# High-part products issued ahead of the wait for the low part, in three TensorE stages of a two-layer cross-attention kernel

## The chip, the core and the metric

One core of a Trainium2 chip runs the whole kernel in one launch. The metric is the device time of the execution in microseconds (us). TensorE multiplies, VectorE (DVE), ScalarE (ACT) and GpSimd (POOL) work on tiles, SyncE (SP) issues the DMAs.

## The reference, cut to what matters

Two attention layers run one after the other on x (4 batches, 1024 rows, 512 features) with a context of 64 rows per batch.

```
h   = tanh(concat[x, softmax(x ctx^T) ctx] W + b) + x          # layer 0
Q   = h Wq^T + bq;  K = ctx Wk^T + bk;  V = ctx Wv^T + bv      # layer 1, 16 heads of 32
A   = softmax(Q K^T / sqrt(32)) V
out = layernorm(h + A Wo^T + bo) * gamma + beta
```

## The kernel before, in words

The 4096 rows are cut into eight blocks of 512 rows, two per batch. A block has four tiles of 128 rows, and the 512 features are four chunks of 128 partitions. Activations lie with features on the partitions, so that a product has 128 features of the weights against 512 rows of the block.

Every operand of a product is held as two fp32r parts: the high part (HI) is a rounded copy of the fp32 value, the low part (LO) is the value less its high part. A product of two such operands is three matmuls into one bank: HI with HI, HI with LO, LO with HI. `split_products` (L408) issues the three in this order for each chunk of the sum. For the weights, which are split once, both parts are long there. For a fresh operand, the high part is made by ScalarE and the low part by VectorE (or GpSimd) right behind it, each with a semaphore of its own:

- h, the operand of the query products: `h_split` of ScalarE (L755 to L757, semaphore `h_hi`), low part by GpSimd for chunks 0 to 2 (L1337 to L1340, `h_lo`) and by VectorE for chunk 3 (L998 to L1001, `h_lo_last`);
- the transposed probabilities, the operand of the attended products: `probs_T_hi` of ScalarE (L780 to L784, `pT_hi`), low part by VectorE (L1058 to L1062, `pT_lo`); in the last block L865 and L1166;
- the attended values, the operand of the output products: `attended_hi` of ScalarE (L786 to L788, `att_hi`), low part by VectorE (L1007 to L1009 with the helper at L990, `att_lo`); in the last block L869 and L1172 (`att7_hi`, `att7_lo`), by halves of 256 rows.

The order of the work is written out by hand for each engine. `run_steps` (L239) runs step 0, then a loop of two iterations with two steps each, then steps 5 and 6. Step c overlaps two blocks: TensorE (`step`, L571 to L611) does layer 0's projection (`layer0_proj`, products with x at L481, with the context at L489 and L490) and the queries of block c + 1, the scores and the transposes of the probabilities (`probs_T`, L527) of block c between them, then the attended products of block c (`attend`, L536, four chunks), layer 0's scores of block c + 2 (L437, and their transposes at L458) and the output products of block c (`output`, L560, four tiles) between the scores of the next block. `queries` (L496) is called with two chunks at a time for the first two and with one for the others. `finish` (L614 to L681) does what is left of block 6 and all of block 7, with the attended products in two halves (`attend7`, L623) and an output of its own for each tile (`output7`, L634, and `output7_last`, L642).

Softmax of a tile goes from TensorE's scores to VectorE (maximum L1038, subtraction L1045), ScalarE (exp L778), VectorE (sum L1054), GpSimd (normalising, L1345) and back to TensorE's transposes (L533). VectorE's layer 0 softmax starts at L1014 behind TensorE's L458.

Ahead of each of the three stages TensorE waits for the low part alone, since it is made after the high part: L500 and L502 for queries, L538 for attended products (all 512 rows at once, ahead of chunk 0), L565 for output products (tile 0 only, chunk by chunk), L625 and L637 in the last block.

Of the kernel before, what the change touches and what calls it, by code (L numbers as in the profile page):

```python
# [31 lines left out]
P = 128  # L32
BATCHES, SEQ, KEYS, D, HEADS = 4, 1024, 64, 512, 16
HEAD_DIM = D // HEADS
CHUNKS = D // P
# [9 lines left out]
PER_BLOCK = 16  # L45
PART = PER_BLOCK // 4
HI, LO = 0, 1
# [40 lines left out]
def build(nc, xT, ctxT, w1, w2, wqT, wkT, wvT, woT, cols, rows, out):  # L88
# [7 lines left out]
    with ExitStack() as stack:  # L96
# [310 lines left out]
        def _(pe):  # L407
            def split_products(out_ap, stat, mov, ks, first, last):  # L408

                for k in ks:  # L410
                    for j, (a, b) in enumerate(((HI, HI), (HI, LO), (LO, HI))):
                        mm = pe.matmul(out_ap, stat(a, k), mov(b, k), start=first and k == ks[0] and j == 0,  # L412
                                       stop=last and k == ks[-1] and j == 2)
                return mm
# [81 lines left out]
            def queries(st, d, chunks, h_chunks):  # L496

                for k in h_chunks:
                    if k < CHUNKS - 1:
                        pe.wait_ge(h_lo, st.at(d, PART * (k + 1)))  # L500
                    else:
                        pe.wait_ge(h_lo_last, st.at(d, PER_BLOCK))  # L502
                    for c in chunks:

                        if c >= 2 and k == 0:
                            pe.wait_ge(tanh_done, st.at(d, PART * (c + 1)))
                        mm = split_products(q_ps[c], lambda l, k: wq_s[:, l, k, c * P:(c + 1) * P],
                                            lambda l, k: act_s[:, l, k, :], [k], k == 0, k == CHUNKS - 1)
                        if k == CHUNKS - 1:
                            mm.then_inc(q_proj, PART)  # L510

# [23 lines left out]

            def attend(st, c):  # L536
                if c == 0:
                    pe.wait_ge(pT_lo, st.at(0, PER_BLOCK))  # L538
                    pe.wait_ge(v_in, 16 * 4 * (st.batch(0) + 1))

                if c >= 2 or st.last_but_one:
                    pe.wait_ge(q_lo, st.at(1, PART * (c + 1)))
                banks = att6_ps if st.last_but_one else att_ps
                for a in range(2):
                    mm = split_products(banks[c], lambda l, k: v_bd[:, l, c, a, :], lambda l, k: pT_s[:, l, 2 * c + a, :],
                                        [0], a == 0, a == 1)
                mm.then_inc(av, PART)

            def output_bank_free(st, t):
# [10 lines left out]
            def output(st, t, ks=ks):  # L560
                if ks[0] == 0:
                    output_bank_free(st, t)
                for k in ks:
                    if t == 0:
                        pe.wait_ge(att_lo, st.at(0, PART * (k + 1)))  # L565
                    mm = split_products(out_ps[t % 2], lambda l, k: act_s[:, l, k, t * P:(t + 1) * P],
                                        lambda l, k: wo_s[:, l, k, :], [k], k == 0, k == CHUNKS - 1)
                if ks[-1] == CHUNKS - 1:
                    mm.then_inc(out_proj, PART)

# [43 lines left out]
            def finish(st):  # L614
                def probs7_T(t):
                    pe.wait_ge(p_norm, st.at(1, PART * (t + 1)))
                    if t >= 1:
                        pe.wait_ge(pT_lo, st.at(1, PART * t))
                    for j in range(PAIRS):
                        mm = pe.transpose(pT_ps[:, j * P:(j + 1) * P], s[:, t % S_BUFS, j * P:(j + 1) * P], ident[:, :])  # L620
                    mm.then_inc(pT_done, PART)

                def attend7(half):  # L623

                    pe.wait_ge(pT_lo, st.at(1, 2 * PART * (half + 1)))  # L625
                    pe.wait_ge(v_in, 16 * 4 * (st.batch(1) + 1))
                    cols = slice(half * HALF, (half + 1) * HALF)
                    for c in range(CHUNKS):
                        for a in range(2):
                            mm = split_products(att7_ps[half][c], lambda l, k: v_bd[:, l, c, a, :],  # L630
                                                lambda l, k: pT_s[:, l, 2 * c + a, cols], [0], a == 0, a == 1)
                        mm.then_inc(av7, 1)

                def output7(t):  # L634
                    for k in ks:
                        if t % 2 == 0:
                            pe.wait_ge(att7_lo, CHUNKS * (t // 2) + k + 1)  # L637
                        mm = split_products(out7_ps[t], lambda l, k: act_s[:, l, k, t * P:(t + 1) * P],
                                            lambda l, k: wo_s[:, l, k, :], [k], k == 0, k == CHUNKS - 1)
                    mm.then_inc(out_proj, PART)  # L640

                def output7_last():  # L642

                    for half, bank in enumerate(out7_last_ps):
                        cols = slice(half * HALF, (half + 1) * HALF)
                        for k in ks:
                            mm = split_products(bank, lambda l, k: act_s[:, l, k, 3 * P:], lambda l, k: wo_s[:, l, k, cols],
                                                [k], k == 0, k == CHUNKS - 1)
                        mm.then_inc(out_proj, PART // 2)

                attend(st, 0)
                attend(st, 1)
                pe.wait_ge(q_lo, st.at(1, PER_BLOCK))
                pe.wait_ge(k_in, 16 * GROUP * (st.batch(1) + 1))
                score_products(st, 1, 0, scores7_ps[0])
                attend(st, 2)
                attend(st, 3)
                output(st, 0)
                pe.wait_ge(att_lo, st.at(0, PER_BLOCK))
                score_products(st, 1, 1, scores7_ps[1])  # L660
                output(st, 1)
                probs7_T(0)
                pe.wait_ge(shift_step, 2)
                score_products(st, 1, 2, scores7_ps[2])
                output(st, 2)
                pe.wait_ge(exp_done, st.at(1, 2 * PART))
                score_products(st, 1, 3, scores7_ps[3])
                probs7_T(1)
                output(st, 3)
                pe.wait_ge(shift_step, 6)  # L670
                attend7(0)
                probs7_T(2)
                pe.wait_ge(r_sum, st.at(0, 3 * PART))
                output7(0)
                probs7_T(3)
                output7(1)
                pe.wait_ge(shift_step, 8)
                attend7(1)
                pe.wait_ge(r_sum, st.at(0, 4 * PART))
                output7(2)  # L680
                output7_last()  # L681

# [824 lines left out]
```

## Time and profile before

| | us |
|---|---|
| median of 3 runs | 466.23 |
| lowest and highest run | 466.17, 466.54 |
| profiled execution, its own time | 466.49 |
| span of that execution, first to last instruction | 464.7 |
| TensorE busy with matmuls in the span | 449.8 |
| VectorE busy | 364.9 |
| ScalarE busy | 240.0 |
| GpSimd busy | 232.2 |

Busy times are of the profiled execution. PE is TensorE's matmuls, PEld its weight loads, which run beside matmuls. A matmul's end is modelled and overlaps the next one's start, so that the distance of two starts tells what a matmul takes of TensorE's time, and its own length does not. Times in the trace count from the start of the span.

### The profile page before, as it was taken

Reading aid. Unit: us, or ns where it says so; the run is one execution under the profiler, and the core shown is the slowest. Engines: PE = TensorE matmul, PEld = TensorE weight load, DVE = VectorE, ACT = ScalarE, POOL = GpSimd, SP = SyncE. Lnnn points to the kernel's source line nnn. Section 1 sums busy time; section 2 is a strip of 40 time slices with the busy share of each in tenths; the row PEclk is TensorE's granted clock in tenths of the full one; section 3 lists DMA queues with packets and bytes.
Section 4 is the critical chain, followed back from the end, with each engine's and each line's share of the span. In section 5 each row is a group of like instructions: output and inputs, shape, how many; then the busy total and the mean of one; then the engine's idle time right before and its main releaser. Section 6 shows DMA issues by size and latency. Waiting matters only on the chain.

```text
span 464.7 us, 7324 instructions
## 1 busy us (share of the span) xinstructions
PE 449.8 (97%) x2340; PEld 376.5 (81%) x2340; DVE 364.9 (79%) x524; ACT 240.0 (52%) x385; POOL 232.2 (50%) x236
## 2 busy tenths in 40 slices
PE   8999999999999999999999999999999999999990
PEld 7888887788878888788887888878887888888880
DVE  4885797779885897669886798668886798788987
ACT  5674646822477226942468135851469225755540
POOL 2031066411668246681568428681458517653585
PEclk9999999999999999999999999999999999999996
DMA  7999147540042530525033450526024350047013
GB/s 258 352 294 229 23 107 166 181 82 12 2 135 69 139 89 26 175 69 140 0 89 115 110 116 0 158 90 158 1 50 155 98 106 2 23 142 199 1 45 136
DMA packets 58268, 50.44 MB, mean 109 GB/s; under 512 B 23680, under 2 KB 40832, under 8 KB 58240
## 3 DMA queue, kind: packets, MB, share of 16 engines
q1 hardware_dynamic: 58240, 50.09, 38.5%
q8 instruction: 14, 0.23, 0.2%
q14 instruction: 14, 0.11, 0.1%
HBM read 28.58 MB, written 20.97 MB: 107 GB/s over the span
## 4 chain that ended last, share of the span: by engine, by line
PE 85%; DVE 6%; issue 3%; ACT 2%; DMA 1%; POOL 1%; SPq 1%; DVEq 0%; ACTq 0%; POOLq 0%
PE acc L412 31%; PE out_ps L412 28%; PE sc_ps L412 14%; PE pT_ps L533 4%; PE pT_ps L447 3%; PE acc L489 2%; PE acc L490 2%; DMA hf<-w 1%; DVE pT_s L1061 1%; ACT pT_s L784 1%; PE pT_ps L412 1%; DVE xf L1223 1%; PE pT_ps L458 1%; PE pT_ps L620 1%; DVE hf L996 1%
## 5 line engine op out<-in xcount | busy, mean ns | idle before, releaser
L1345 POOL TENSOR_TENSOR s<-s,rden 128x1024 f32<-128x1024 f32 x28 | 58.1, 2076 | 127.2 <-DVE rden L1056 127.2
L412 PE MATMUL acc<-x_s,w_s 128*128 128x512 f32 x384 | 96.1, 398 | 0.0
L412 PE MATMUL out_ps<-wo_s,act_s 128*128 128x512 f32 x360 | 91.4, 399 | 0.2
L412 PEld LDWEIGHTS acc<-x_s,w_s 128*128 128x128 f32 x384 | 70.4, 188 | 15.3
L412 PEld LDWEIGHTS out_ps<-wo_s,act_s 128*128 128x128 f32 x360 | 65.5, 188 | 14.4 <-DVE act_s L990 0.8
L778 ACT ACTIVATE s<-s 128x1024 f32<-128x1024 f32 x28 | 29.7, 1062 | 75.1 <-DVE s L1045 75.1
L412 PEld LDWEIGHTS sc_ps<-k_bd,q_s 128*128 128x128 f32 x360 | 46.8, 190 | 2.9 <-DVE q_s L990 0.3
L412 PE MATMUL out_ps<-act_s,wq_s 128*128 128x512 f32 x192 | 48.2, 399 | 0.3 <-DVE act_s L1000 0.3
L412 PE MATMUL sc_ps<-k_bd,q_s 128*128 128x256 f32 x360 | 48.0, 283 | 0.0
L412 PE MATMUL acc<-act_s,wq_s 128*128 128x512 f32 x192 | 47.9, 399 | 0.0
L1368 POOL TENSOR_TENSOR r<-r,bcast 128x512 f32<-128x512 f32 x28 | 36.0, 1287 | 20.8 <-ACT r L800 20.8
L1061 DVE TENSOR_TENSOR pT_s<-pT_ps,pT_s 128x1024 fp32r<-128x1024 f32 x28 | 33.8, 1206 | 13.7 <-ACT pT_s L784 13.7
L412 PEld LDWEIGHTS out_ps<-act_s,wq_s 128*128 128x128 f32 x192 | 35.4, 188 | 8.9 <-DVE act_s L1000 0.9
L412 PEld LDWEIGHTS acc<-act_s,wq_s 128*128 128x128 f32 x192 | 35.5, 188 | 8.2
L1339 POOL TENSOR_TENSOR act_s<-hf,act_s 128x512 fp32r<-128x512 f32 x24 | 31.3, 1304 | 16.3 <-ACT act_s L757 16.3
L1370 POOL TENSOR_TENSOR r<-r,bcast 128x512 f32<-128x512 f32 x28 | 36.7, 1311 | 4.0
L996 DVE TENSOR_TENSOR hf<-hf,xf 128x512 f32<-128x512 f32 x32 | 31.1, 971 | 9.7 <-ACT hf L753 9.7
L784 ACT CAST pT_s<-pT_ps 128x1024 fp32r<-128x1024 f32 x28 | 28.2, 1008 | 18.4 <-PE pT_ps L533 18.4
L1335 POOL TENSOR_TENSOR x_s<-xf,x_s 128x512 fp32r<-128x512 f32 x24 | 30.3, 1293 | 14.0 <-ACT x_s L747 14.0
L1045 DVE TENSOR_TENSOR s<-sc_ps,mx 128x1024 f32<-128x1024 f32 x28 | 34.3, 1225 | 1.0
L757 ACT CAST act_s<-hf 128x512 fp32r<-128x512 f32 x32 | 19.8, 620 | 29.1 <-DVE hf L996 28.9
L1054 DVE TENSOR_REDUCE den<-s 128x16 f32<-128x1024 f32 x28 | 33.7, 1203 | 0.4 <-issue 0.4
(167 smaller groups left out, 760.7 us busy)
## 6 DMA issues: line engine op xcount, KB each, us to landing
h_scr<-h_turn SPq DMA_DIRECT2D x32, 256.0 KB, 4.9
r<-h_scr SPq DMA_DIRECT2D x28, 256.0 KB, 2.7
out<-r SPq DMA_DIRECT2D x28, 256.0 KB, 2.0
xf<-xT SPq DMA_DIRECT2D x6, 1024.0 KB, 5.6
xf<-xT SPq DMA_DIRECT2D x8, 256.0 KB, 5.0
cw_b<-cw_scr SPq DMA_DIRECT2D x6, 256.0 KB, 3.9
hf<-w SPq DMA_DIRECT2D x4, 256.0 KB, 4.4
h_turn<-wkT SPq DMA_DIRECT2D x4, 256.0 KB, 6.1
```

The source lines that it names most:

```text
L412: mm = pe.matmul(out_ap, stat(a, k), mov(b, k), start=first and k == ks[0] and j == 0, stop=last and k == ks[-1] and j == 2)
L778: act.activation(s[:, t % S_BUFS, :], s[:, t % S_BUFS, :], ACT.Exp, scale=SCALE).then_inc(exp_done, PART)
L784: act.copy(pT_s[:, HI, :, t * P:(t + 1) * P], pT_ps[:, :].rearrange("p (j n) -> p j n", j=PAIRS)).then_inc(pT_hi, PART)
L996: dve.tensor_tensor(h, h, xf[:, c, :], ALU.add).then_inc(h_sum, PART)
L1045: dve.tensor_tensor(by_head(s[:, t % S_BUFS, :]), by_head(sc_ps[:, :]), mx[:, t, :].unsqueeze(2).to_broadcast((P, HEADS, KEYS)), ALU.subtr ...
L1054: dve.tensor_reduce(den[:, t, :], by_head(s[:, t % S_BUFS, :]), AX_X, ALU.add).then_inc(softmax_step, SUM - SUB)
L1061: dve.tensor_tensor(pT_s[:, LO, :, t * P:(t + 1) * P], pT_ps[:, :].rearrange("p (j n) -> p j n", j=PAIRS), hi, ALU.subtract).then_inc(pT_l ...
L1335: pool.tensor_tensor(x_s[:, LO, c, :], xf[:, c, :], x_s[:, HI, c, :].bitcast(F32), ALU.subtract).then_inc(x_lo, PART)
L1339: pool.tensor_tensor(act_s[:, LO, c, :], hf[:, c, :], act_s[:, HI, c, :].bitcast(F32), ALU.subtract).then_inc(h_lo, PART if c < CHUNKS - 2 ...
L1345: pool.tensor_tensor(p, p, rden[:, t, :].unsqueeze(2).to_broadcast((P, HEADS, KEYS)), ALU.mult).then_inc(p_norm, PART)
L1368: pool.tensor_tensor(r[:, t, :], r[:, t, :], bcast[:, 0, :], ALU.mult).then_inc(y_step, PART // 2)
L1370: pool.tensor_tensor(r[:, t, :], r[:, t, :], bcast[:, 1, :], ALU.add).then_inc(y_step, PART // 2)
```

## The change

In `queries`, `attend` and `attend7` TensorE waits for the high part of the fresh operand first, issues the two products that need only that part (HI and LO of the weights with HI of the operand), then waits for the low part and issues the third product (HI of the weights with LO of the operand). In `queries` the first two products of all chunks of a call go ahead of the wait, and the third products of all of them follow. In `attend` and `attend7` only chunk 0 has the wait between; the order of the six products of a chunk is the new one for all four chunks. In `output` and `output7` the order of the three matmuls stays (there the fresh operand is the stationary one), and the wait for the low part moves behind the second of them. `output7_last` and the projections are as before, and no other engine's program is touched.

```diff
--- before.py
+++ after.py
@@ -496,16 +496,19 @@
             def queries(st, d, chunks, h_chunks):
 
                 for k in h_chunks:
+                    pe.wait_ge(h_hi, st.at(d, PART * (k + 1)))
+                    for c in chunks:
+
+                        if c >= 2 and k == 0:
+                            pe.wait_ge(tanh_done, st.at(d, PART * (c + 1)))
+                        for l in (HI, LO):
+                            pe.matmul(q_ps[c], wq_s[:, l, k, c * P:(c + 1) * P], act_s[:, HI, k, :], start=k == 0 and l == HI, stop=False)
                     if k < CHUNKS - 1:
                         pe.wait_ge(h_lo, st.at(d, PART * (k + 1)))
                     else:
                         pe.wait_ge(h_lo_last, st.at(d, PER_BLOCK))
                     for c in chunks:
-
-                        if c >= 2 and k == 0:
-                            pe.wait_ge(tanh_done, st.at(d, PART * (c + 1)))
-                        mm = split_products(q_ps[c], lambda l, k: wq_s[:, l, k, c * P:(c + 1) * P],
-                                            lambda l, k: act_s[:, l, k, :], [k], k == 0, k == CHUNKS - 1)
+                        mm = pe.matmul(q_ps[c], wq_s[:, HI, k, c * P:(c + 1) * P], act_s[:, LO, k, :], start=False, stop=k == CHUNKS - 1)
                         if k == CHUNKS - 1:
                             mm.then_inc(q_proj, PART)
 
@@ -535,15 +538,19 @@
 
             def attend(st, c):
                 if c == 0:
-                    pe.wait_ge(pT_lo, st.at(0, PER_BLOCK))
+                    pe.wait_ge(pT_hi, st.at(0, PER_BLOCK))
                     pe.wait_ge(v_in, 16 * 4 * (st.batch(0) + 1))
 
                 if c >= 2 or st.last_but_one:
                     pe.wait_ge(q_lo, st.at(1, PART * (c + 1)))
-                banks = att6_ps if st.last_but_one else att_ps
+                bank = (att6_ps if st.last_but_one else att_ps)[c]
                 for a in range(2):
-                    mm = split_products(banks[c], lambda l, k: v_bd[:, l, c, a, :], lambda l, k: pT_s[:, l, 2 * c + a, :],
-                                        [0], a == 0, a == 1)
+                    for l in (HI, LO):
+                        pe.matmul(bank, v_bd[:, l, c, a, :], pT_s[:, HI, 2 * c + a, :], start=a == 0 and l == HI, stop=False)
+                if c == 0:
+                    pe.wait_ge(pT_lo, st.at(0, PER_BLOCK))
+                for a in range(2):
+                    mm = pe.matmul(bank, v_bd[:, HI, c, a, :], pT_s[:, LO, 2 * c + a, :], start=False, stop=a == 1)
                 mm.then_inc(av, PART)
 
             def output_bank_free(st, t):
@@ -562,9 +569,12 @@
                     output_bank_free(st, t)
                 for k in ks:
                     if t == 0:
+                        pe.wait_ge(att_hi, st.at(0, PART * (k + 1)))
+                    for l in (HI, LO):
+                        pe.matmul(out_ps[t % 2], act_s[:, HI, k, t * P:(t + 1) * P], wo_s[:, l, k, :], start=k == 0 and l == HI, stop=False)
+                    if t == 0:
                         pe.wait_ge(att_lo, st.at(0, PART * (k + 1)))
-                    mm = split_products(out_ps[t % 2], lambda l, k: act_s[:, l, k, t * P:(t + 1) * P],
-                                        lambda l, k: wo_s[:, l, k, :], [k], k == 0, k == CHUNKS - 1)
+                    mm = pe.matmul(out_ps[t % 2], act_s[:, LO, k, t * P:(t + 1) * P], wo_s[:, HI, k, :], start=False, stop=k == CHUNKS - 1)
                 if ks[-1] == CHUNKS - 1:
                     mm.then_inc(out_proj, PART)
 
@@ -622,21 +632,29 @@
 
                 def attend7(half):
 
-                    pe.wait_ge(pT_lo, st.at(1, 2 * PART * (half + 1)))
+                    pe.wait_ge(pT_hi, st.at(1, 2 * PART * (half + 1)))
                     pe.wait_ge(v_in, 16 * 4 * (st.batch(1) + 1))
                     cols = slice(half * HALF, (half + 1) * HALF)
                     for c in range(CHUNKS):
                         for a in range(2):
-                            mm = split_products(att7_ps[half][c], lambda l, k: v_bd[:, l, c, a, :],
-                                                lambda l, k: pT_s[:, l, 2 * c + a, cols], [0], a == 0, a == 1)
+                            for l in (HI, LO):
+                                pe.matmul(att7_ps[half][c], v_bd[:, l, c, a, :], pT_s[:, HI, 2 * c + a, cols], start=a == 0 and l == HI,
+                                          stop=False)
+                        if c == 0:
+                            pe.wait_ge(pT_lo, st.at(1, 2 * PART * (half + 1)))
+                        for a in range(2):
+                            mm = pe.matmul(att7_ps[half][c], v_bd[:, HI, c, a, :], pT_s[:, LO, 2 * c + a, cols], start=False, stop=a == 1)
                         mm.then_inc(av7, 1)
 
                 def output7(t):
                     for k in ks:
                         if t % 2 == 0:
+                            pe.wait_ge(att7_hi, CHUNKS * (t // 2) + k + 1)
+                        for l in (HI, LO):
+                            pe.matmul(out7_ps[t], act_s[:, HI, k, t * P:(t + 1) * P], wo_s[:, l, k, :], start=k == 0 and l == HI, stop=False)
+                        if t % 2 == 0:
                             pe.wait_ge(att7_lo, CHUNKS * (t // 2) + k + 1)
-                        mm = split_products(out7_ps[t], lambda l, k: act_s[:, l, k, t * P:(t + 1) * P],
-                                            lambda l, k: wo_s[:, l, k, :], [k], k == 0, k == CHUNKS - 1)
+                        mm = pe.matmul(out7_ps[t], act_s[:, LO, k, t * P:(t + 1) * P], wo_s[:, HI, k, :], start=False, stop=k == CHUNKS - 1)
                     mm.then_inc(out_proj, PART)
 
                 def output7_last():
```

## Rows read from the trace of the kernel before

**Rows 1.** The page, parts 1 (busy us, share of span, instructions) and 4 (chain).

```profile
PE 449.8 (97%) x2340; PEld 376.5 (81%) x2340; DVE 364.9 (79%) x524; ACT 240.0 (52%) x385; POOL 232.2 (50%) x236
...
PE 85%; DVE 6%; issue 3%; ACT 2%; DMA 1%; POOL 1%; SPq 1%; DVEq 0%; ACTq 0%; POOLq 0%
```

**Rows 2.** Waits of the weight loads: us in total, times, longest us.

```profile
PEld sc_ps L412 <- DVE pT_s L1061: 1.6, 3, 0.5
PEld pT_ps L533 <- POOL s L1345: 1.2, 3, 0.6
...
PEld out_ps L412 <- DVE act_s L1000: 0.9, 2, 0.8
PEld out_ps L412 <- DVE act_s L990: 0.8, 2, 0.5
...
PEld out_ps L412 <- DVE pT_s L1061: 0.5, 1, 0.5
...
PEld pT_ps L620 <- POOL s L1406: 0.5, 1, 0.5
```

**Rows 3.** Timeline of TensorE, 193 to 203 us: start, us, what.

```profile
193.35 3.06 PE L412 MATMUL acc<-act_s,wq_s 128*128 128x512 f32 x12
196.49 3.03 PE L412 MATMUL sc_ps<-pT_s,v_bd 128*128 128x512 f32 x12
```

**Rows 4.** Timeline of TensorE, the same place one step later.

```profile
246.90 3.04 PE L412 MATMUL acc<-act_s,wq_s 128*128 128x512 f32 x12
249.78 2.94 PE L412 MATMUL sc_ps<-pT_s,v_bd 128*128 128x512 f32 x12
```

**Rows 5.** Timeline of TensorE, the same place one step earlier.

```profile
140.25 3.04 PE L412 MATMUL acc<-act_s,wq_s 128*128 128x512 f32 x12
143.32 3.03 PE L412 MATMUL sc_ps<-pT_s,v_bd 128*128 128x512 f32 x12
```

**Rows 6.** Timeline of ScalarE and VectorE ahead of rows 3's second row.

```profile
194.11 1.00 ACT L784 CAST pT_s<-pT_ps 128x1024 fp32r<-128x1024 f32 x1
...
195.21 1.23 DVE L1061 TENSOR_TENSOR pT_s<-pT_ps,pT_s 128x1024 fp32r<-128x1024 f32 x1 [0.85 <-ACT pT_s L784]
```

**Rows 7.** Chain of waits in time, 140 to 200 us: start, us, what.

```profile
146.35 2.72 PE acc L412 x12
...
168.78 0.23 PE acc L490
...
170.43 2.80 PE acc L412 x12
...
189.91 2.82 PE acc L412 x12
```

**Rows 8.** Timeline of TensorE and VectorE, queries of step 0.

```profile
80.25 1.64 PE L412 MATMUL out_ps<-act_s,wq_s 128*128 128x512 f32 x6
...
81.48 0.69 DVE L1000 TENSOR_TENSOR act_s<-hf,act_s 128x512 fp32r<-128x512 f32 x1 [0.81 <-ACT act_s L757]
...
82.23 1.66 PE L412 MATMUL out_ps<-act_s,wq_s 128*128 128x512 f32 x6 [0.34 <-DVE act_s L1000]
...
83.73 2.96 PE L412 MATMUL acc<-act_s,wq_s 128*128 128x512 f32 x12
```

**Rows 9.** Timeline of TensorE, end of the last block.

```profile
444.40 3.03 PE L412 MATMUL acc<-pT_s,v_bd 128*128 128x256 f32 x24
447.54 3.16 PE L412 MATMUL out_ps<-wo_s,act_s 128*128 128x512 f32 x12
450.53 1.59 PE L412 MATMUL sc_ps<-wo_s,act_s 128*128 128x256 f32 x12
```

**Rows 10.** Timeline of GpSimd, TensorE and VectorE, 190 to 206 us.

```profile
190.31 1.91 POOL L1345 TENSOR_TENSOR s<-s,rden 128x1024 f32<-128x1024 f32 x1
...
192.56 1.04 PE L533 MATMUL pT_ps<-ident,s 128*128 128x128 f32 x8
...
205.93 0.69 DVE L1014 TENSOR_REDUCE s<-pT_ps 128x256 f32<-128x512 f32 x1 [0.83 <-PE pT_ps L458]
```

## The prediction

> **What bounds the kernel now.** I read the page first, then the table of waits, then the timeline of TensorE alone around each wait, and last the chain of waits for the price of undisturbed groups. TensorE is busy 97% of the span, 85% of the chain that ended last lies on it [rows 1], and the reader should see from this that only time in which TensorE stands still at a wait that the change loosens can be won; what the other engines do matters only where they hold TensorE up. The table of waits shows few such places [rows 2]: four times the weight load of the attended products waited about half a microsecond for the low part of the transposed probabilities (three on the bank sc_ps, one on out_ps), twice the weight load of query products waited for the low part of the last chunk of h (0.8 us and 0.1), and twice (both in the last block) the output products waited for the low part of the attended values. The other rows of the table, such as the transposes' waits for GpSimd, have releasers that the change doesn't touch.
>
> **Attended products.** What one stop costs is the difference between a block with it and a block without. With it, the twelve query products ahead and the attended products start 3.14 us apart (196.49 - 193.35), and the twelve attended products show 3.03 us [rows 3]. Without it, the same two starts are 2.88 us apart and the twelve show 2.94 [rows 4]. So a stop costs 0.26 of idle time and 0.09 of refilling, 0.35 us. One block has a smaller one, 3.07 apart and 3.03 long [rows 5]: 0.19 + 0.09 = 0.28. The other two of the seven blocks have none that I can see. Four at 0.35 and one at 0.28 make **1.68 us**.
>
> Does the stop go? ScalarE's copy of the high part ends at 195.11, VectorE's subtraction for the low part runs from 195.21 to 196.44 [rows 6]. TensorE could start at 193.35 + 2.88 = 196.23, so the high part is 1.1 us early. The four products on it take 4 x 0.233 (2.80 per twelve [rows 7]) = 0.93 us, until 197.16; the low part, at 196.44, is then 0.7 us early. What is queued behind the new wait for it is two products, then the rest of the block; ScalarE's copy of attended chunk 0 waits for those two, and they end as early as the sixth product did. The stop is gone, not moved.
>
> **Query products.** The stop of 0.8 is in the first step: six products start at 80.25, the next six at 82.23, the following twelve at 83.73 [rows 8]. 3.48 us stand where twelve such products after transposes take 2.88 [rows 4]: **0.60 us**. VectorE's subtraction for chunk 3 starts at 81.48, released by ScalarE's copy of the high part, and ends at 82.17 [rows 8]. TensorE would come to chunk 3 at 82.23 - 0.5 = 81.7; the high part is there, and four products on it last until 82.6, when the low part is there too. The margin for the high part is only some 0.2 us, so this term can lose a little.
>
> **Output products.** Their order does not change, only the wait slides from ahead of the first to ahead of the third product of a chunk. In the seven blocks ahead of the last no output product waits for a low part: 0. In the last block the table has two such stops, 0.8 us together [rows 2]. The first, in tile 0, gives nothing: behind these products come transposes that wait 0.5 us for GpSimd's normalising (L620, L1406 [rows 2]), which hangs on ScalarE's and VectorE's work and not on the output products; TensorE would merely stand there longer. The second, in tile 2, does count. A group that follows without a stop starts 0.16 us ahead of the modelled end of the one before (246.90 + 3.04 against 249.78 [rows 4]); 444.40 + 3.03 less 0.16 is 447.27, and the output products start at 447.54, 0.27 late, and take 2.99 us (450.53 - 447.54 [rows 9]) where twelve take 2.80 [rows 7]. That is 0.27 + 0.19 = **0.46 us**; VectorE's residual sum for that tile waits for these products and starts the end of the kernel. If the refilling at the third chunk stays, 0.36 is left.
>
> **What is added.** 145 waits: 12 per block in seven blocks and 16 in the set-up for queries, 7 and 28 for attended and output products, 10 in the last block. Each is due long after its semaphore rose. Price: query groups, which hold a wait every third product today, take 2.82 us per twelve (the row at 189.91), projection groups without any 2.80 (the one at 170.43) [rows 7]; so -0.005 to 0.005 us each at the most, within 0.7 us in all. I take 0, as 0.02 is less than groups of one kind differ by. No DMA and no instruction of SP's, GpSimd's, ScalarE's or VectorE's queue is added or moved.
>
> **The new order.** 384 query and 216 attended products are issued so that the two with the same moving operand follow each other, where before the two with the same weights did. Nothing in the trace runs in just that order for long; nearest is the pair at the end of each projection, of which the second (L490) puts other weights on the same moving operand: 0.23 us, as a product of the groups beside it [rows 7]. So 0. The bounds are the fastest and slowest groups, 2.72 (attended products, at 146.35) and 2.82 per twelve [rows 7]: 32 query groups could gain 0.10 each, -3.2 us, and 14 full and 2 double half-wide attended groups lose 0.10 each, +1.6 us.
>
> Here a rule speaks against the change. The rows show one weight load for every matmul, 2340 and 2340 [rows 1], the repeated weights of the old order included, so there is no saved load that a new order could lose. The Trainium skill (TensorE: Matmul & The Clock Gate, Step-by-step: what each phase is for) says that weights typically stay put over many matmuls, so that one loads them once and multiplies repeatedly. By that rule the old order would save a load per triple and the new one would not; by the rows the sum stays as it is.
>
> **What is late next.** Softmax of the next tiles could take the place of the removed wait: GpSimd's normalising of tile 3 ends at 192.22, and the transposes that need it start at 192.56 [rows 10], 0.34 us of slack, as much as one stop. But that chain starts anew in every block behind TensorE: VectorE stands idle 0.83 us for TensorE's transposes of layer 0's scores, ahead of L1014 [rows 10], shortly after the attended products. So it moves ahead with TensorE, and the gains of the blocks add up.
>
> **Sum.** 1.68 + 0.60 + 0.46 = 2.74 us. The profiled execution took 466.49 us (span 464.7, 1.8 around it), 0.26 over the median of the runs, 466.23. 466.49 - 2.74 = 463.75; for the median, 466.23 - 2.74 = **463.5 us**, 0.6% faster.
>
> **Rivals.**
> *The softmax chain becomes the bound.* If VectorE and GpSimd do not move ahead with TensorE, TensorE can lead by the slack of 0.34 us once, and keeps the 0.46 at the end: 466.23 - 0.80 = 465.4. For it: three times the transposes already waited for GpSimd's L1345, 0.6 us at the longest [rows 2]. Against it: the 0.83 us idle. 10%.
> *The order of weights counts.* 200 times the same weights follow themselves today. If that is cheaper, by 0.235 - 0.227 = 0.008 us at most (a product of the slowest against one of the fastest groups [rows 7]), 1.6 us go: 465.1, at the edge of what can be told. 2340 loads for 2340 matmuls speak against it. 5%. The rule above, of weights loaded once, is the one that would make it so.
> *The order helps.* If query groups fall to the 2.72 of attended ones, 3.2 us more: 460.3. Nothing but the spread of the groups speaks for it. 4%.
> *Every added wait stops the weight loads from running ahead* and costs the refill seen behind a stop, 0.09 us: 145 x 0.09 = 13 us, 476.5. It decides from 2.74 / 145 = 0.019 us a wait; the query groups' 0.005 speak against it, but there the wait follows three products and now two come between. Slower, 5%.
> *The change doesn't do what it says*, as the wait for the low part holds up the products ahead of it in the queue as well: 466.2. Today's queue runs up to a waiting load without a gap (query groups, [rows 7]), which speaks against it. 4%.
>
> **How the numbers follow.** The forecast has 72%. A measurement of this kernel can tell about 0.2%, 0.9 us. Faster by more: the forecast, the helping order, half of the order of weights and a fourth of the first rival, 0.81; within: the rest of those two and the last, 0.14; slower: 0.05. The range takes 463.5 with the added waits at 0.7 and part of the attended loss at the top, and to the first rival's 465.4; below, about half of the query groups' bound: 461.9 to 465.5.
>
> **What the profile after would show.** The rows of VectorE L1061 and L1000 are gone from TensorE's waits, and the starts of query and attended products stand 2.88 apart in every block; the wait of L620 for GpSimd near 440 is longer by about 0.3; the last output products start right behind the attended ones; groups stay at 2.72 to 2.82. Wrong it is if the waits on GpSimd's normalising (L1345) grow from block to block, if query groups leave 2.80, or if a wait for a low part shows up two or four products later.

## The result, and the profile after

The changed kernel takes 465.32 us (median of 12 runs, 464.98 to 467.84) where the kernel before takes 466.48 on the same chip: ratio 0.998, 95% interval 0.9973 to 0.9987. That is 1.16 us won, where 2.74 were forecast. The profiled execution took 465.04 us, its span 463.2.

The page after, parts 1 and 4, beside [rows 1]:

```profile
PE 448.2 (97%) x2340; PEld 376.3 (81%) x2340; DVE 367.5 (79%) x524; ACT 239.1 (52%) x385; POOL 232.3 (50%) x236
...
PE 89%; DVE 5%; issue 1%; DMA 1%; POOL 1%; ACT 1%; SPq 1%; DVEq 0%; POOLq 0%; ACTq 0%
```

The one number that should make a reader stop is VectorE's: the same 524 instructions, 2.6 us more busy time (364.9 before). Some operation got longer, and none of its own was touched. One line alone, the subtraction of layer 0's row maxima, grew from 4.5 to 6.0 us for its eight operations.

The waits of the weight loads after (us in total, times, longest us), beside [rows 2]:

```profile
PEld sc_ps L412 <- DVE s L1063: 1.7, 4, 0.5
...
PEld pT_ps L536 <- POOL s L1363: 1.3, 3, 0.7
...
PEld pT_ps L630 <- POOL s L1424: 0.8, 1, 0.8
PEld out_ps L574 <- DVE r L1098: 0.7, 3, 0.2
```

The rows for the low part of the probabilities and of h are gone; of those for the attended values one is left, 0.2 us of a weight load (L657). In their place stand two that were not there: the scores of tile 1 wait for VectorE's subtraction of tile 0 (L1063, which empties their bank), and the output products of tile 2 for its residual sum of tile 0 (L1098). (Lines of VectorE, ScalarE and GpSimd are 18 higher than before.)

TensorE's timeline after, at the places of [rows 8], [rows 3] and [rows 9], and the new stop:

```profile
79.96 1.18 PE L505 MATMUL out_ps<-act_s,wq_s 128*128 128x512 f32 x4
...
82.85 0.63 PE L505 MATMUL acc<-act_s,wq_s 128*128 128x512 f32 x2
...
192.36 0.72 PE L505 MATMUL acc<-act_s,wq_s 128*128 128x512 f32 x2
...
195.25 1.09 PE L549 MATMUL sc_ps<-pT_s,v_bd 128*128 128x512 f32 x4
...
200.71 1.98 PE L447 MATMUL pT_ps<-x_s,ctx_b 128*128 128x512 f32 x8
...
213.00 0.40 PE L577 MATMUL out_ps<-wo_s,act_s 128*128 128x512 f32 x1
213.41 1.69 PE L412 MATMUL sc_ps<-k_bd,q_s 128*128 128x256 f32 x12
...
448.63 1.57 PE L412 MATMUL sc_ps<-wo_s,act_s 128*128 128x256 f32 x12
```

The queries of step 0 take 82.85 - 79.96 = 2.89 us for twelve instead of 3.48, and 195.25 - 192.36 = 2.89 stand between queries and attended products instead of 3.14: both stops are gone as forecast. But at 213.00 one product is followed by the next group 0.41 later instead of 0.23.

Why is VectorE late there? Its timeline with GpSimd's, ahead of that stop and in the last block:

```profile
196.09 5.06 POOL L1353 TENSOR_TENSOR x_s<-xf,x_s 128x512 fp32r<-128x512 f32 x4 [2.04 <-ACT x_s L765]
...
204.56 0.69 DVE L1032 TENSOR_REDUCE s<-pT_ps 128x256 f32<-128x512 f32 x1 [0.83 <-PE pT_ps L458]
...
205.24 1.29 POOL L1388 TENSOR_TENSOR r<-r,bcast 128x512 f32<-128x512 f32 x1
205.28 0.42 DVE L1034 TENSOR_REDUCE mx<-s 128x4 f32<-128x256 f32 x1
205.74 1.08 DVE L1036 TENSOR_TENSOR s<-s,mx 128x256 f32<-128x256 f32 x1
...
208.03 0.42 DVE L1043 TENSOR_TENSOR s<-s,rden 128x256 f32<-128x256 f32 x1
...
448.88 0.69 DVE L1199 TENSOR_TENSOR xf<-out_ps,xf 128x512 f32<-128x512 f32 x1 [0.30 <-issue]
...
450.11 1.29 POOL L1386 TENSOR_TENSOR r<-r,bcast 128x512 f32<-128x512 f32 x1
450.63 1.31 DVE L1250 SCALAR_TENSOR_TENSOR xf<-xf,rstd,bcast 128x512 f32<-128x512 f32 x1
451.87 0.41 DVE L1217 TENSOR_TENSOR xf<-sc_ps,xf 128x256 f32<-128x256 f32 x1
```

And the same operations in the timeline of the kernel before, with the start of TensorE's layer 0 scores (L447):

```profile
197.08 5.05 POOL L1335 TENSOR_TENSOR x_s<-xf,x_s 128x512 fp32r<-128x512 f32 x4 [2.18 <-ACT x_s L747]
...
202.08 1.98 PE L447 MATMUL pT_ps<-x_s,ctx_b 128*128 128x512 f32 x8
...
206.21 1.28 POOL L1370 TENSOR_TENSOR r<-r,bcast 128x512 f32<-128x512 f32 x1
207.11 0.67 DVE L1018 TENSOR_TENSOR s<-s,mx 128x256 f32<-128x256 f32 x1
...
208.99 0.43 DVE L1025 TENSOR_TENSOR s<-s,rden 128x256 f32<-128x256 f32 x1
...
450.79 0.69 DVE L1181 TENSOR_TENSOR xf<-out_ps,xf 128x512 f32<-128x512 f32 x1 [0.77 <-issue]
...
451.55 1.29 POOL L1368 TENSOR_TENSOR r<-r,bcast 128x512 f32<-128x512 f32 x1
452.54 0.85 DVE L1232 SCALAR_TENSOR_TENSOR xf<-xf,rstd,bcast 128x512 f32<-128x512 f32 x1
453.31 0.41 DVE L1199 TENSOR_TENSOR xf<-sc_ps,xf 128x256 f32<-128x256 f32 x1
```

L1036 (L1018 before) subtracts layer 0's row maxima; L1043 (L1025) has the same form and takes 0.42. The subtraction takes 0.67 before and 1.08 after, and both times it ends 0.28 behind the last of GpSimd's affine operations (times gamma, plus beta, for the layer norm of the block before): 206.21 + 1.28 = 207.49 and 207.78; 205.24 + 1.29 = 206.53 and 206.82. It does so in all five blocks of either kernel where a GpSimd operation runs when it begins, and lasts 0.42 to 0.43 in the three where none does. Near the end the same happens to the scaled result of tile 1 (L1250): it begins 1.91 us earlier than before, ends 0.54 to 0.55 behind GpSimd's operation in both kernels (453.39 - 452.84; 451.94 - 451.40), and the residual sum behind it comes only 1.44 earlier. What TensorE won there, 0.46, is lost in that one operation.

Where the time went, from the first matmul of one block's layer 0 scores (L447) to the next block's, the last column to the scores of the last block (L412), in us:

| step | 0 | 1 | 2 | 3 | 4 | 5 | 6 |
|---|---|---|---|---|---|---|---|
| before | 45.95 | 53.24 | 53.17 | 53.20 | 53.16 | 53.18 | 50.44 |
| after | 45.39 | 52.96 | 52.93 | 53.59 | 52.79 | 53.14 | 50.39 |

Step 0 keeps its 0.56. Steps 1 to 6 keep 0.59 of the 1.68 of the attended products. Step 3, which had no attended stop to win, takes 0.39 longer: the stop of the scores at 213 is new in it, and that of the transposes at 245, behind GpSimd's normalising, stays (0.40 us, 0.36 before). With nothing left of the output products' term, these give 0.56 + 0.59 = 1.15 of the 1.16 us won.

### The profile page after: what moved, and what is told of

Read it like the earlier page. It is cut to its first block, busy times and chain, and to the rows that moved or that the text cites. A ratio compares the mean times of both kernels' runs of the same rounds, so it can differ in the third digit from the quotient of the medians.

```text
span 463.2 us, 7358 instructions
## 1 busy us (share of the span) xinstructions
PE 448.2 (97%) x2340; PEld 376.3 (81%) x2340; DVE 367.5 (79%) x524; ACT 239.1 (52%) x385; POOL 232.3 (50%) x236
## 2 busy tenths in 40 slices
DMA packets 58268, 50.44 MB, mean 109 GB/s; under 512 B 23680, under 2 KB 40832, under 8 KB 58240
## 4 chain that ended last, share of the span: by engine, by line
PE 89%; DVE 5%; issue 1%; DMA 1%; POOL 1%; ACT 1%; SPq 1%; DVEq 0%; POOLq 0%; ACTq 0%
PE acc L412 19%; PE out_ps L574 11%; PE sc_ps L412 9%; PE acc L505 6%; PE out_ps L505 6%; PE out_ps L577 6%; PE pT_ps L536 5%; PE acc L511 3%; PE out_ps L511 3%; PE pT_ps L447 3%; PE acc L549 3%; PE sc_ps L549 2%; PE out_ps L412 2%; PE acc L489 2%; PE acc L490 2%
## 5 line engine op out<-in xcount | busy, mean ns | idle before, releaser
L412 PE MATMUL acc<-x_s,w_s 128*128 128x512 f32 x384 | 96.2, 398 | 0.0
L412 PEld LDWEIGHTS acc<-x_s,w_s 128*128 128x128 f32 x384 | 70.4, 188 | 15.4
L574 PE MATMUL out_ps<-wo_s,act_s 128*128 128x512 f32 x224 | 71.6, 400 | 0.0
L412 PEld LDWEIGHTS sc_ps<-k_bd,q_s 128*128 128x128 f32 x360 | 46.6, 190 | 4.2 <-DVE s L1063 1.7
L412 PE MATMUL sc_ps<-k_bd,q_s 128*128 128x256 f32 x360 | 48.4, 284 | 0.0
L574 PEld LDWEIGHTS out_ps<-wo_s,act_s 128*128 128x128 f32 x224 | 40.0, 189 | 8.0 <-DVE r L1098 0.7
L577 PE MATMUL out_ps<-wo_s,act_s 128*128 128x512 f32 x112 | 44.3, 396 | 0.0
L505 PE MATMUL acc<-act_s,wq_s 128*128 128x512 f32 x128 | 40.9, 400 | 0.0
L1014 DVE TENSOR_TENSOR hf<-hf,xf 128x512 f32<-128x512 f32 x32 | 31.5, 983 | 9.7 <-ACT hf L771 9.7
L505 PE MATMUL out_ps<-act_s,wq_s 128*128 128x512 f32 x128 | 36.4, 401 | 0.0
L1063 DVE TENSOR_TENSOR s<-sc_ps,mx 128x1024 f32<-128x1024 f32 x28 | 34.3, 1225 | 1.0
L1056 DVE TENSOR_REDUCE mx<-sc_ps 128x16 f32<-128x1024 f32 x28 | 33.4, 1194 | 0.6 <-PE sc_ps L412 0.6
```

The lines of the kernel that those rows point to most:

```text
L505: pe.matmul(q_ps[c], wq_s[:, l, k, c * P:(c + 1) * P], act_s[:, HI, k, :], start=k == 0 and l == HI, stop=False)
L574: pe.matmul(out_ps[t % 2], act_s[:, HI, k, t * P:(t + 1) * P], wo_s[:, l, k, :], start=k == 0 and l == HI, stop=False)
L577: mm = pe.matmul(out_ps[t % 2], act_s[:, LO, k, t * P:(t + 1) * P], wo_s[:, HI, k, :], start=False, stop=k == CHUNKS - 1)
L1014: dve.tensor_tensor(h, h, xf[:, c, :], ALU.add).then_inc(h_sum, PART)
L1056: dve.tensor_reduce(mx[:, t, :], by_head(sc_ps[:, :]), AX_X, ALU.max).then_inc(softmax_step, MAX)
L1063: dve.tensor_tensor(by_head(s[:, t % S_BUFS, :]), by_head(sc_ps[:, :]), mx[:, t, :].unsqueeze(2).to_broadcast((P, HEADS, KEYS)), ALU.subtr ...
```

## The experiments

**Theory 1.** A VectorE operation with two operands in SBUF is held while a GpSimd operation runs. GpSimd's chain (four subtractions for x, then the affine operations of tiles 2 and 3) starts from ScalarE's work, which does not wait for the attended products, so it does not gain what TensorE gains there: it starts 3.73 us behind the last query products in both kernels (197.08 - 193.35 [rows 3]; 196.09 - 192.36), while TensorE's layer 0 scores start 8.73 behind them before (202.08) and 8.35 after (200.71). VectorE's subtraction begins earlier inside the same GpSimd operation and ends where it did. **Theory 2.** The new order of the products or the added waits cost TensorE what is missing. **Theory 3.** GpSimd's normalising gives the pace of the loop (the first rival of the prediction).

### The three parts alone

Each is the kernel before with the new `queries`, with the new `attend` and `attend7`, or with the new `output` and `output7`.

> Only the query products take the new order; attended and output products keep the old one. By the prediction's terms 0.60 us is won, all in step 0, so 465.6 us where the kernel before takes 466.2. Theory 1 (a VectorE operation on two operands in SBUF is held until GpSimd's running affine ends, so TensorE's lead in the looped blocks is eaten; step 0 has no such affine): the same 0.5 to 0.6, kept to the end. Theory 2 (the new order or the added waits cost TensorE time): less than 0.3, with query groups over 2.82 us per twelve. Theory 3 (GpSimd's normalising of the next block's tiles gives the pace of the loop): about 0.3, with longer waits of the transposes for GpSimd.

Measured: 465.93 against 466.56, ratio 0.9982 (0.9973 to 0.9991). 0.63 us is won; step 0 takes 45.36 and steps 1 to 5 what they took before (53.22, 53.15, 53.22, 53.14, 53.17). This term stands as forecast, and so theory 2 fails for the order of the query products and their waits.

> Only the attended products take the new order. By the prediction's terms 1.68 us is won (464.5). Theory 1: the waits of the attended products for the transposes' low part are gone, but VectorE's subtraction of layer 0's scores then runs into GpSimd's last affine and lasts about 1.1 us instead of 0.67, and TensorE stands at the output products of tile 2 and the scores of tile 1 for some 0.4 us a block: only 0.4 to 0.8 us is won. Theory 2: a loss of TensorE time inside the groups of twelve, no stop behind them. Theory 3: the stop comes up at the transposes that wait for GpSimd's normalising.

Measured: 465.98, ratio 0.9987 (0.9978 to 0.9996). 0.58 us is won instead of 1.68. Steps 1 to 6 keep 316.39 - 315.90 = 0.49, with the same new waits as the whole change, 1.7 and 0.7 us, and VectorE's subtraction lasts 0.91, 1.06, 0.64, 1.07 and 1.04 in the five blocks. Theory 1's number; the loss is with this part.

> Only the output products wait later; their order is unchanged. By the prediction's terms 0.46 us is won at the last block. Theory 1: TensorE ends 0.46 earlier, but VectorE's scaled result of tile 1 (128x512 from two operands in SBUF) then begins earlier inside GpSimd's affine and ends where it did: 0 to 0.15 us won. Theory 2 (added waits cost): 0 or slower.

Measured: 466.35, ratio 0.9995 (0.9986 to 1.0003). In the profile TensorE's lead is there (VectorE's residual sum of tile 2 begins 0.64 earlier, 0.18 of which was there at the start of step 6 already), and the residual sum behind the held operation begins 0.17 earlier: nothing of the 0.46 is left.

### One more operation on GpSimd

The addition of beta to tile 3, where the step is not the last but one (the condition is left out here):

```
-pool.tensor_tensor(r[:, t, :], r[:, t, :], bcast[:, 1, :], ALU.add).then_inc(y_step, PART // 2)
+pool.tensor_tensor(r[:, t, :], r[:, t, :], bcast[:, 1, :], ALU.add).then_inc(y_step, 1)
+pool.wait_ge(y_step, st.at(d, PART * t + PART // 2 + 1))
+pool.tensor_tensor(r[:, t, :], r[:, t, :], bcast[:, 1, :], ALU.add).then_inc(y_step, PART // 2 - 1)
```

> The changed kernel, in which GpSimd adds beta twice to tile 3 of five blocks (one more operation of 1.3 us on 128x512, behind the others; the output is not the reference's there). GpSimd itself is idle for some 8 us after it, and the result is only stored. Theory 1: in those five blocks VectorE's subtraction of layer 0's scores is held until this operation ends, 1.4 us longer (about 2.5 us instead of 1.1), and TensorE waits that much more at the scores of tile 1: 5 x 1.4 = 7 us slower, 472. Theories 2 and 3: within 0.3 us of the changed kernel, 465.3.

Measured: 464.84, ratio 0.9967 (0.9955 to 0.9978), not slower than the changed kernel. The expected 472 was wrong, and the timeline of this kernel says how:

```profile
205.04 1.29 POOL L1389 TENSOR_TENSOR r<-r,bcast 128x512 f32<-128x512 f32 x1
205.58 1.03 DVE L1036 TENSOR_TENSOR s<-s,mx 128x256 f32<-128x256 f32 x1
206.41 1.36 POOL L1391 TENSOR_TENSOR r<-r,bcast 128x512 f32<-128x512 f32 x1
```

VectorE's subtraction ends at 206.61, again 0.28 behind the operation that ran when it began (L1389, until 206.33), not behind the added one; so in all five blocks. Here the hold lasts for one GpSimd operation, and the waiting one goes ahead of GpSimd's next. Theory 1 was too coarse in this and goes on in the narrower form; theories 2 and 3 are not told apart by a run in which nothing moved.

### GpSimd's last operation taken out of the way, in both kernels

First by leaving out: of the addition of beta to tile 3 in the looped blocks, only 8 of 512 columns are done (the condition is left out here).

```
+pool.tensor_tensor(r[:, t, 0:8], r[:, t, 0:8], bcast[:, 1, 0:8], ALU.add).then_inc(y_step, PART // 2)
```

> The changed kernel, in which GpSimd adds beta to only 8 of the 512 columns of tile 3 in the looped blocks (1.29 us falls to some 0.2; the output is not the reference's there). Theory 1 as the run with a third operation left it (a VectorE operation on two operands in SBUF is held until the GpSimd operation that runs when it begins has ended, and by that one only): VectorE's subtraction of layer 0's scores finds no GpSimd operation running and lasts 0.43 us instead of 1.08, TensorE's stops at the output products of tile 2 and the scores of tile 1 in the looped blocks go, and 0.9 to 1.3 us are won against the changed kernel: 464.2. Theories 2 and 3 (order and waits, GpSimd's normalising): within 0.2 us of the changed kernel, 465.3.

> The same edit on the kernel before (the output is not the reference's there either). Theory 1: VectorE's subtraction falls from 0.67 to 0.43 us, but TensorE does not wait for that chain there, the attended products' wait for the low part still decides: 0 to 0.3 us won. If GpSimd's operations cost the kernel before as much as the changed one, 0.9 us or more are won and theory 1 does not explain the lost gain.

Then by order, with no work left out (the conditions around these lines are not shown):

```
+affine(st, -1, 2)
 x_split(st, 2, range(CHUNKS))
-for t in range(2, TILES):
-    affine(st, -1, t)
+affine(st, -1, 3)
```

> The changed kernel with GpSimd's two operations for tile 2 moved ahead of its four subtractions for x, into 2 us in which GpSimd waits for ScalarE; nothing is left out. GpSimd's last operation then ends some 2.2 us earlier. Theory 1: VectorE's subtraction of layer 0's scores begins after it and lasts 0.43 us, as in the run with the shortened operation: 0.9 to 1.3 us won against the changed kernel, 464.2. Theories 2 and 3: 465.3. If x's low part now comes late, TensorE waits at layer 0's scores, and it is slower.

> The same move on the kernel before. Theory 1: 0 to 0.3 us won, as with the shortened operation, since there the attended products' wait for the low part decides. If the move is worth 0.9 us here too, the lost gain of the change is not what it gives back.

| kernel | us | ratio to before, 95% interval |
|---|---|---|
| changed, shortened operation | 463.97 | 0.9948 (0.9935 to 0.9961) |
| before, shortened operation | 466.54 | 0.9999 (0.9988 to 1.001) |
| changed, early operations | 464.33 | 0.9947 (0.9934 to 0.9959) |
| before, early operations | 466.39 | 0.9998 (0.9989 to 1.0007) |

The row of VectorE's subtraction (times, busy us, mean ns) in the groups by line of the changed kernel,

```profile
L1036 DVE TENSOR_TENSOR s<-s,mx 128x256 f32<-128x256 f32 x8 | 6.0, 748 | 0.3
```

and in the one with the early operations:

```profile
L1036 DVE TENSOR_TENSOR s<-s,mx 128x256 f32<-128x256 f32 x8 | 3.4, 425 | 0.3
```

The timeline of the latter shows GpSimd done ahead of the subtraction, and TensorE without the stop ahead of the scores:

```profile
196.05 1.29 POOL L1388 TENSOR_TENSOR r<-r,bcast 128x512 f32<-128x512 f32 x1
197.30 5.05 POOL L1353 TENSOR_TENSOR x_s<-xf,x_s 128x512 fp32r<-128x512 f32 x4
...
203.75 1.29 POOL L1388 TENSOR_TENSOR r<-r,bcast 128x512 f32<-128x512 f32 x1
...
206.51 0.42 DVE L1036 TENSOR_TENSOR s<-s,mx 128x256 f32<-128x256 f32 x1
...
213.69 0.40 PE L577 MATMUL out_ps<-wo_s,act_s 128*128 128x512 f32 x1
213.93 1.60 PE L412 MATMUL sc_ps<-k_bd,q_s 128*128 128x256 f32 x12
```

This settles the loop. The same edit is worth nothing to the kernel before and 1.0 to 1.4 us to the changed one by the medians (464.33 and 463.97 against 465.32), some 1.5 by the ratios to the kernel before, whose intervals lie apart. Steps 1 to 6 take 314.38 and 314.40 us instead of 316.39 before and 315.80 after: 2.0 won where 0.59 had been. Order and added waits are all still there, so theory 2 is out. The transposes' waits for GpSimd's normalising fall from 1.3 to 0.8 us (0.7 to 0.4 for the longest) without an edit to the normalising, so theory 3 had a place where part of the delay shows, not its cause.

### The end of the last block

GpSimd's four affine operations on tiles 2 and 3 of the last block but one run beside VectorE's last work. They were cut to 8 of 512 columns, in both kernels (multiplication shown, the addition is cut in the same way):

```
+cols = slice(0, 8 if st.last_but_one and d == 0 and t >= 2 else D)
-pool.tensor_tensor(r[:, t, :], r[:, t, :], bcast[:, 0, :], ALU.mult)
+pool.tensor_tensor(r[:, t, cols], r[:, t, cols], bcast[:, 0, cols], ALU.mult)
```

> The changed kernel, in which GpSimd's four operations on tiles 2 and 3 of the last block but one work on 8 of 512 columns (those tiles of the output are not the reference's). Theory 1: VectorE's scaled result of tile 1 at 450.6 is no longer held and lasts 0.75 us instead of 1.31, the residual sum of the last tile follows TensorE, and the two centring operations last 1.5 instead of 2.63: about 1.6 us won against the changed kernel, 463.7. Rival (TensorE's last products give the end): the time stays within 0.2 us of the changed kernel.

> The same edit on the kernel before. Theory 1: the scaled result falls only from 0.85 to 0.75 us and the centring from 2.64 to 1.5: about 1.2 us won against the kernel before, 465.3. The changed kernel then gains 0.4 us more from the edit than this one: the 0.46 that the prediction counted for the output products. Rival: no difference between the two.

Measured: 461.96, ratio 0.9905 (0.9891 to 0.9918), and 464.79, ratio 0.9961 (0.9947 to 0.9975). Timeline of the changed kernel so cut:

```profile
450.62 0.75 DVE L1250 SCALAR_TENSOR_TENSOR xf<-xf,rstd,bcast 128x512 f32<-128x512 f32 x1
451.29 0.42 DVE L1217 TENSOR_TENSOR xf<-sc_ps,xf 128x256 f32<-128x256 f32 x1
...
453.30 1.41 DVE L1241 SCALAR_TENSOR_TENSOR xf<-xf,mv,bcast 128x512 f32<-128x512 f32 x2
```

and of the kernel before so cut:

```profile
452.42 0.21 POOL L1371 TENSOR_TENSOR r<-r,bcast 128x8 f32<-128x8 f32 x1
452.55 1.87 DVE L1232 SCALAR_TENSOR_TENSOR xf<-xf,rstd,bcast 128x512 f32<-128x512 f32 x1
452.59 1.28 POOL L1431 TENSOR_TENSOR xf<-xf,bcast 128x512 f32<-128x512 f32 x1
454.35 0.41 DVE L1199 TENSOR_TENSOR xf<-sc_ps,xf 128x256 f32<-128x256 f32 x1
```

In the first the operation falls from 1.31 to 0.75 us, as expected, and the residual sum of the last tile stands at 451.29, 2.02 earlier than before: 1.44 at the scores of the last block and the 0.46 of the output products, which leaves 0.12, about the hold that before had too (0.85 us against 0.75). So the term of the output products is real where nothing holds VectorE. The size was more than expected, 3.4 us against the changed kernel instead of 1.6, since the small operations of the root, which the hold also met, fell too (1.03 and 0.57 to 0.16 each) and GpSimd's own work ends earlier. In the second the scaled result meets GpSimd's next full operation, which the cut had moved up, and ends 0.55 behind that (454.42 - 453.87): a third place with the same 0.55. These rows do not fit the narrower form of theory 1: when VectorE's operation begins, at 452.55, GpSimd's shortened one runs (until 452.63), and the one that holds VectorE begins 0.04 behind VectorE's. Which of two operations goes first when their records begin so close is not shown by any run. The difference between the two kernels, 2.8 us, holds this new collision and so does not give the 0.46 by itself. But the rows take it apart: the residual sums of the last tile lie 3.06 us apart (454.35 - 451.29), of which 1.45 was there at the scores of the last block (412.06 - 410.61) and 1.12 is the collision (1.87 - 0.75). The 0.49 left is near the 0.46.

### Two versions meant to be faster

Both have the early operations. One also moves `scaled_result7(1)` behind `variance7(3)`; the other splits GpSimd's four operations on tiles 2 and 3 near the end into halves of 256 columns.

> The changed kernel with GpSimd's early operations for tile 2 (464.3 in the run of that alone) and VectorE's scaled result of tile 1 moved behind the statistics of the last tile. Theory 1: the statistics and ScalarE's root come 1.3 us earlier, but VectorE's work behind them grows by the same operation and still meets GpSimd's: within 0.4 us of 464.3. If the held operation delays the end only through the root, 1 us is won, 463.3.

> The changed kernel with GpSimd's early operations for tile 2, and GpSimd's four operations on tiles 2 and 3 near the end split into halves of 256 columns (nothing left out). Theory 1: a VectorE operation is held until a piece of some 0.65 us has ended instead of one of 1.29, so some 0.5 us of the 1.7 held near the end come back: 463.8. If the hold goes by the time that GpSimd works in all and not by its single operations: 464.3.

Measured: 464.10, ratio 0.9955 (0.9941 to 0.9969), and 464.03, ratio 0.995 (0.9937 to 0.9963): neither differs from the early operations alone. From VectorE's residual sum of tile 2 to the end of its last operation, 12.01 us pass with the moved operation and 11.77 with the halves, where the early operations alone take 11.55. With halves, by its timeline,

```profile
448.86 0.76 DVE L1250 SCALAR_TENSOR_TENSOR xf<-xf,rstd,bcast 128x512 f32<-128x512 f32 x1
...
455.24 1.18 DVE L1238 SCALAR_TENSOR_TENSOR rstd<-ysq,rstd 128x2 f32<-128x2 f32 x1
456.54 2.01 DVE L1250 SCALAR_TENSOR_TENSOR xf<-xf,rstd,bcast 128x256 f32<-128x256 f32 x3
```

the scaled result is free, but an operation on 128x2 and the last three (1.54 in the changed kernel) are held instead, because GpSimd is busy later: the eight halves take it 6.86 us from first start to last end, the four operations 5.86. The time of the halves alone (463.4 to 464.7 by its interval) does not tell 463.8 from 464.3; by the profile the expected 0.5 us did not come. The three versions beat both kernels; the early operations alone are the smallest edit that does.

## Why the prediction was wrong, by its own steps

- **What bounds the kernel:** the view held in the steps, where TensorE stood still at the places named. It did not hold at the end: from the residual sum of tile 2 on (448.88) the chain that ended last lies on VectorE, and there some 3.4 us went when GpSimd's operations alone were shortened (461.96).
- **Query products, 0.60:** measured 0.56 in the profile, 0.63 alone.
- **Attended products, 1.68:** the stops went as worked out (2.89 us between the two starts). With VectorE's operation out of GpSimd's way, steps 1 to 6 win 2.0: the 1.68, and most of the rest, 0.26, from the stop of the transposes at 245, which was 0.36 in the kernel before, is 0.10 there, and which the prediction had put among those that the change leaves alone. As the change stands, 0.59 remains.
- **Output products, 0.46:** the time came at TensorE (the last group starts 1.90 us earlier, 450.53 [rows 9] against 448.63; 1.44 of it was there at the scores of the last block, 412.06 and 410.62) and was lost in one held VectorE operation behind it. The transposes near 440 wait 0.8 instead of 0.5 us for GpSimd, the 0.3 that the prediction named.
- **What is late next: this is the step that failed.** "That chain starts anew in every block behind TensorE [...] so it moves ahead with TensorE, and the gains of the blocks add up." The start does move: VectorE is idle 0.83 us ahead of L1032 as it was ahead of L1014 [rows 10]. But the third operation of the chain ends by GpSimd's clock, and GpSimd's chain stays 3.73 us behind the last query products, while TensorE gains 0.38 between them and the layer 0 scores. In that block VectorE comes to the subtraction 0.50 us into GpSimd's operation instead of 0.90, and waits the difference. Of the 1.68 us that the sum counted as kept, 0.59 was left. The idle time shows that the first operation waits for TensorE; it says nothing of the ones behind it. The sign was in the trace of before: 0.67 us for L1018 beside 0.43 for L1025, one form, two lengths.
- **Added waits and new order, 0:** held. Twelve query products take 2.89 us (2.88 [rows 4] before). No weight load was lost with the order: 2340 for 2340 matmuls again. The rule of the Trainium skill that spoke against the change (TensorE: Matmul & The Clock Gate, Step-by-step: what each phase is for), weights that stay put, shows no effect here.
- **Rivals:** the first one's time, 465.4, is near the measured one, and its condition is half true, as GpSimd does not move ahead with TensorE; but its sum is not what happened: TensorE did not use up 0.34 us of slack at the normalising once and keep 0.46 at the end, it was stopped anew in steps 2, 3, 5 and 6 by an operation that the prediction did not look at. The other rivals need longer or shorter groups of twelve or a wait that reaches back; the traces show none. That 465.32 lies inside the stated range is luck: its slow end was set by this rival and by prices for the added waits and the new order, none of which is the loss that was measured. Of the three signs of being wrong that the prediction named, none points to the step that failed.

The Trainium skill (SBUF — State Buffer, Who interferes with whom) states that a VectorE instruction with two inputs in SBUF contends with a GpSimd instruction that reads SBUF, that the ports which the two share are an exclusive lock, and that the order of issue decides which of them blocks. The trace agrees: the subtraction ends 0.28 us behind GpSimd's operation in ten blocks of ten, and lasts 0.42 to 0.43 as soon as GpSimd is not there. It agrees the other way round too: in the kernel before GpSimd's normalising takes 2.35 to 2.36 us in the seven places where it begins inside a held VectorE addition with two operands in SBUF (L996), and 1.90 to 1.91 in the seven where it begins inside a maximum whose operand is in PSUM (L1038).

## What to carry to other kernels

Before counting a lead of one engine as kept, go through each operation of the chain that must follow it and ask whose clock it ends by; an operation whose duration differs from another of the same form, or between blocks, may be ending by someone else's. Where two engines hold each other, a change that moves only one of them may be worth nothing until the other's work is put where the first does not need it, and the edit that does this may look worthless when tried alone.

## What the runs showed of the hardware that was not expected

- In the loop the hold goes by the single GpSimd operation: with one more behind it (206.41), VectorE's operation still ended 0.28 behind the first and went ahead of the second. One operation in the shortened kernel before (452.55) waited for a GpSimd operation that began 0.04 us after it.
- The hold is in every block of the kernel before as well: of the 32 additions that make h (L996, 0.63 to 0.70 us free) 15 last 0.92 to 1.74 us and end 0.55 behind GpSimd's operation.
- What is held depends on the operands, not on the size: the maximum L1034, with one operand in SBUF, takes 0.42 us in the middle of a GpSimd operation, while one on 128x2 with two, 0.16 us alone, took 1.03. The subtraction L1063, of the same operation as L1036 but with one of its operands in PSUM, takes 1.22 to 1.23 us in all 28 cases, 21 of which begin while GpSimd works.
- VectorE's recorded duration holds the waiting: the eight subtractions show 6.0 us busy after the change and 3.4 with the early operations, for the same work. So a growth of its busy time need not be more work.
